# A recurrent stage (RWKV, 64 turns on one core): the same operations in another order on TensorE, ScalarE, GpSimd and VectorE

**Trace summary.** How to read it: one execution, slowest core, us unless ns; L and a number is a source line. 1 busy time by engine, 2 the same in 40 slices (tenths; PEclk the granted TensorE clock), 3 DMA queues, 4 the chain that set the end, 5 groups by cost and what they waited for, 6 DMA issues and landing times. The chain is left out here.

```text
span 4925.6 us, 101446 instructions
## 1 busy us (share of the span) xinstructions
PE 4365.6 (89%) x37343; PEld 2832.4 (58%) x37343; DVE 3533.1 (72%) x5243; ACT 3137.7 (64%) x5627; POOL 1980.0 (40%) x2268
## 2 busy tenths in 40 slices
PE   8999788989879987888888888879989989999888
PEld 6767556657667762333333333457666767777565
DVE  7978776667763348999999996663348976666747
ACT  6878676667764346778777787673347854444356
POOL 4445354124327742444444443027744422222327
PEclk9999899999989998999999999989999999999999
DMA  2000000000021131000000000221130000000110
GB/s 104 2 2 3 2 1 1 1 13 3 3 73 52 52 97 36 0 1 1 0 0 1 1 1 0 57 84 53 53 99 19 3 2 1 2 2 2 55 54 35
DMA packets 123883, 119.27 MB, mean 24 GB/s; under 512 B 19472, under 2 KB 103952, under 8 KB 122640
## 3 DMA queue, kind: packets, MB, share of 16 engines
q1 hardware_dynamic: 106000, 77.11, 5.1%
q0 software_dynamic: 17408, 35.69, 2.5%
HBM read 82.34 MB, written 30.41 MB: 23 GB/s over the span
## 5 line engine op out<-in xcount | busy, mean ns | idle before, releaser
L1759 POOL DMA_INDIRECT L_ffn_xg<-L_ffn_xrows,L_ffn_take x272 | 263.3, 968 | 282.7 <-DVE L_ffn_take L2054 200.5
L2944 POOL TENSOR_TENSOR L_xattn_E<-L_xattn_E,L_xattn_rz 128x1024 f32<-128x1024 f32 x64 | 123.8, 1934 | 470.0 <-DVE L_xattn_rz L3164 470.0
L1823 PEld LDWEIGHTS L_ffn_ps<-L_ffn_early_down,L_ffn_mT 128*128 128x128 f32 x1904 | 248.4, 191 | 105.1 <-issue 78.0
L1765 POOL DMA_INDIRECT L_ffn_yrows<-L_ffn_yo,L_ffn_put x272 | 268.3, 987 | 99.8 <-issue 58.5
L2262 PE MATMUL L_attn_ps<-L_attn_rl,L_attn_wcv 128*128 128x512 f32 x512 | 238.5, 609 | 51.4 <-ACT L_attn_rl L2402 51.4
L1803 PE MATMUL L_ffn_ps<-L_ffn_up,L_ffn_xT 128*128 x544 | 258.3, 557 | 21.0 <-issue 8.6
L1823 PE MATMUL L_ffn_ps<-L_ffn_early_down,L_ffn_mT 128*128 x1904 | 259.5, 276 | 2.5 <-DVE L_ffn_yo L2084 1.3
L2247 PE MATMUL L_attn_ps<-L_attn_mix,L_attn_wck 128*128 128x512 f32 x512 | 247.0, 605 | 2.0 <-DVE L_attn_xw L2641 0.2
L1913 ACT ACTIVATE L_ffn_mT<-L_ffn_ps 128x512 f32<-128x512 f32 x136 | 81.2, 597 | 236.0 <-PE L_ffn_ps L1812 236.0
L2473 POOL TENSOR_TENSOR L_attn_rl<-L_attn_rl 128x1024 f32<-128x1024 f32 x64 | 128.3, 2005 | 256.1 <-ACT L_attn_rl L2398 256.1
L2073 DVE TENSOR_TENSOR L_ffn_m<-L_ffn_b,L_ffn_ps 128x512 f32<-128x512 f32 x136 | 93.6, 688 | 187.7 <-PE L_ffn_ps L1803 187.7
(11 more groups left out here) (619 smaller groups left out, 13676.7 us busy)
## 6 DMA issues: line engine op xcount, KB each, us to landing
L_ffn_row_hot<-L_ffn_yrows SPq DMA_DIRECT2D x32, 256.0 KB, 2.9
L_ffn_col_hot<-L_ffn_yrows SPq DMA_DIRECT2D x32, 256.0 KB, 3.3
L_ffn_w<-in_L_ffn_e_W SPq DMA_DIRECT2D x32, 256.0 KB, 4.1
L_ffn_xrows<-L_ffn_xtok SPq DMA_DIRECT2D x42, 192.0 KB, 2.1
L_ffn_xg<-L_ffn_xrows,L_ffn_take POOLq DMA_INDIRECT x272, 2.5
L_ffn_yrows<-L_ffn_yo,L_ffn_put POOLq DMA_INDIRECT x272, 2.3
main_x<-in_xT SPq DMA_DIRECT2D x8, 512.0 KB, 8.0
main_ctx<-in_ctxT SPq DMA_DIRECT2D x4, 1024.0 KB, 11.5
```

What stands on the lines that cost most here:

```text
L1759: pool.indirect_dma_start(xg[t % RING][:], None, xrows, bass.IndirectOffsetOnAxis(ap=take[:, t:t + 1], axis=0)) \
L1765: pool.indirect_dma_start(yrows, bass.IndirectOffsetOnAxis(ap=put[:, t:t + 1], axis=0), yo[t % RING][:], None).then_inc(scattered[t % RING ...
L1823: g = pe.matmul(ps[1][:, 3, 0:P], mT[u][0:rows[a], a * P:(a + 1) * P], down[a][:, bass.ds(at, P)], start=(a == 0), stop=(a == FT - 1))
L2944: pool.tensor_tensor(E[u][:, j], E[u][:, j], rz[u][:, j].rearrange("p (a o) -> p a o", o=1).to_broadcast([P, 8, P]), ALU.mult).then_inc(no ...
```

**Old kernel.**

| | us |
|---|---|
| median of three runs | 4930.34 |
| the profiled execution, its own time | 4927.41 |
| its span, first to last instruction | 4925.6 |
| the touched stage in the span, about | 1860 to 3113 |

**Computes.**

```python
for l in range(4):
    h = layer_norm(x, ln1_w[l]); prev = time_shift(h)
    k = (h * mix_k[l] + prev * (1 - mix_k[l])) @ k_w[l].T
    v = (h * mix_v[l] + prev * (1 - mix_v[l])) @ v_w[l].T
    r = sigmoid((h * mix_r[l] + prev * (1 - mix_r[l])) @ r_w[l].T)
    x = x + (r * wkv_scan(k, v, time_decay[l], time_first[l])) @ o_w[l].T
    h = layer_norm(x, ln2_w[l]); prev = time_shift(h)
    kk = (h * cmix_k[l] + prev * (1 - cmix_k[l])) @ ck_w[l].T     # 128 -> 512
    vv = square(relu(kk)) @ cv_w[l].T                             # 512 -> 128
    rr = sigmoid((h * cmix_r[l] + prev * (1 - cmix_r[l])) @ cr_w[l].T)
    x = x + rr * vv
return layer_norm(x, lnf_w)
```

**Change tried.** All places in the tables are new. No step is added, removed or altered, and no wait. VectorE's `prepare` (weights of the next layer, three times in all) moves too, and so do the end turns' steps.

```diff
@@ tensor
-   (-0.5, variance1), (21.2, keys), (30.9, values), (37.7, receptance), (50.8, output),
-   (56.3, variance2), (62.2, hidden 0), (61.4, receptance2),
-   (67.2, hidden 1), (76.3, contract 0), (76.5, contract 1), (77.5, centred)
-   end turns: (8.8, variance1), (21.5, end_sum), (25.3, end_variance2)
+   (6.3, variance1), (24.1, keys), (33.9, values), (39.6, receptance), (54.6, output),
+   (59.1, variance2), (69.8, hidden 0), (71.9, receptance2),
+   (72.9, hidden 1), (81.4, contract 0), (82.2, contract 1), (82.3, centred)
+   end turns: (17.9, variance1), (30.9, end_sum), (36.1, end_variance2)
@@ scalar
-   (-23.0, square1), (12.2, half_mixed_r), (0.9, half_mixed_k), (-2.4, rstd1), (24.2, exp_r), (28.2, ln_r),
-   (29.5, ln_denominator), (17.3, exp_ab), (22.0, exp_g), (32.8, reciprocal), (39.3, square2), (41.3, rstd2),
-   (45.2, half_mixed), (43.0, half_mixed_r2), (50.8, rectified 0), (59.3, squared), (56.4, rectified 1),
-   (49.2, exp_rr), (57.0, ln_rr), (57.3, sigmoid_rr)
+   (-21.5, square1), (12.7, half_mixed_r), (1.5, half_mixed_k), (-2.9, rstd1), (23.7, exp_r), (29.1, ln_r),
+   (30.0, ln_denominator), (18.4, exp_ab), (22.3, exp_g), (32.6, reciprocal), (38.7, square2), (41.0, rstd2),
+   (45.2, half_mixed), (43.9, half_mixed_r2), (51.5, rectified 0), (57.4, squared), (56.8, rectified 1),
+   (58.1, exp_rr), (59.3, ln_rr), (59.5, sigmoid_rr)
@@ gpsimd
-   (13.9, denominator), (19.5, denominator_r), (22.7, quotient), (30.4, normal2), (41.5, squared)
+   (7.7, denominator), (10.1, denominator_r), (10.9, quotient), (16.1, normal2), (30.6, squared)
@@ vector
-   (7.0, normal1), (21.9, mix_r), (10.5, mix_key), (29.7, clamp_r), (22.0, running_max), (23.3, exponents_ab),
-   (25.6, exponent_g), (26.8, clamp_g), (25.7, weighted), (28.6, scan_den), (34.6, scan_num), (34.6, bonus),
-   (34.8, numerator), (44.6, residual1), (55.2, mix_k), (54.2, mix_r2), (57.2, clamp_rr), (71.1, gated), (73.6, residual2)
-   prepare: -8.5; end turns: (9.8, normal1), (26.9, end_close)
+   (10.7, normal1), (26.3, mix_r), (12.2, mix_key), (34.9, clamp_r), (19.0, running_max), (23.7, exponents_ab),
+   (24.7, exponent_g), (27.8, clamp_g), (31.7, weighted), (29.9, scan_den), (35.4, scan_num), (36.2, bonus),
+   (39.9, numerator), (47.5, residual1), (56.3, mix_k), (56.0, mix_r2), (66.2, clamp_rr), (73.1, gated), (74.8, residual2)
+   prepare: -0.4; end turns: (15.1, normal1), (31.2, end_close)
```

More of the change, by code:

```diff
@@ L2293, in _ @@
             interleaved((0, TURNS, 0, PERIOD, (
-                            (-0.5, variance1), (21.2, keys), (30.9, values), (37.7, receptance), (50.8, output),
[L2295 to L2298, removed]
+                            (6.3, variance1), (24.1, keys), (33.9, values), (39.6, receptance), (54.6, output),
+                            (59.1, variance2), (69.8, lambda m: hidden(m, 0)), (71.9, receptance2),
+                            (72.9, lambda m: hidden(m, 1)), (81.4, lambda m: contract(m, 0)),
+                            (82.2, lambda m: contract(m, 1)), (82.3, centred))),
+                        (TURNS, NT, END, END_PERIOD, ((17.9, variance1), (30.9, end_sum), (36.1, end_variance2))))
         @block.scalar
@@ L2437, in _ @@
             interleaved((0, TURNS, 0, PERIOD, (
-                            (-23.0, square1), (12.2, half_mixed_r), (0.9, half_mixed_k), (-2.4, rstd1), (24.2, exp_r), (28.2, ln_r),
[L2439 to L2443, removed]
+                            (-21.5, square1), (12.7, half_mixed_r), (1.5, half_mixed_k), (-2.9, rstd1), (23.7, exp_r), (29.1, ln_r),
+                            (30.0, ln_denominator), (18.4, exp_ab), (22.3, exp_g), (32.6, reciprocal),
+                            (38.7, square2), (41.0, rstd2), (45.2, half_mixed), (43.9, half_mixed_r2), (51.5, lambda m: rectified(m, 0)), (57.4, squared),
+                            (56.8, lambda m: rectified(m, 1)),
+                            (58.1, exp_rr), (59.3, ln_rr), (59.5, sigmoid_rr))),
+                        (TURNS, NT, END, END_PERIOD, ((-5.0, square1), (1.8, rstd1), (13.3, end_square2), (19.0, end_rstd2))))
         @block.gpsimd
@@ L2475, in _ @@
             pool.wait_ge(w_steps, 1)
-            staggered(TURNS, PERIOD, (13.9, denominator), (19.5, denominator_r), (22.7, quotient), (30.4, normal2),
-                      (41.5, squared))
+            staggered(TURNS, PERIOD, (7.7, denominator), (10.1, denominator_r), (10.9, quotient), (16.1, normal2), (30.6, squared))
         @block.vector
@@ L2649, in _ @@
             interleaved((0, TURNS, 0, PERIOD, (
-                            (7.0, normal1), (21.9, mix_r), (10.5, mix_key), (29.7, clamp_r), (22.0, running_max), (23.3, exponents_ab),
[L2651 to L2655, removed]
+                            (10.7, normal1), (26.3, mix_r), (12.2, mix_key), (34.9, clamp_r), (19.0, running_max), (23.7, exponents_ab),
+                            (24.7, exponent_g), (27.8, clamp_g), (31.7, weighted), (29.9, scan_den), (35.4, scan_num),
+                            (36.2, bonus), (39.9, numerator), (47.5, residual1), (56.3, mix_k), (56.0, mix_r2),
+                            (66.2, clamp_rr),
+                            (73.1, gated), (74.8, residual2))),
+                        (1, NL - 1, PERIOD, PERIOD, ((-0.4, prepare),)),
+                        (TURNS, NT, END, END_PERIOD, ((15.1, normal1), (31.2, end_close))))
 def padded_attention(nc, k, d, col, early, ahead):
```

**Estimate beforehand.** A ring of waits through several engines, 18.13 us a turn, bounds the kernel. 60 x (18.13 - 16.21) = 115, plus 6 from fill and drain, off 4927.4 gives 4806, median 4809 us; range 4773 to 4880.

**After the run.** The kernel now needs 2.6% less time.

| | before | after |
|---|---|---|
| median of the runs | 4930.20 us (4 runs) | 4800.23 us (4 runs, 4794.15 to 4803.23) |
| the profiled execution, its own time | 4927.41 us | 4802.65 us |
| its span | 4925.6 us | 4800.8 us |
| gated to gated, mean of turns 0 to 60 | 18.13 us | 16.04 us |

The ratio of the times is 0.9735, with a 95% interval of 0.9718 to 0.9752: 130 us faster. In the profiled executions the touched stage went from 1254.67 to 1116.73 us (from its first instruction on ScalarE to the next part's first), which is 137.9 less, while the rest of the program took 13.2 us more in this profile: 5.4 ahead of the stage and 7.8 behind it. No instruction was changed there. A sample is the window of 1560 us ahead of the stage, where TensorE has nearly the same number of matmuls (13719 and 13708) but is 5.5 us longer busy.

What follows compares the result with a forecast made beforehand.

Steps and rivals of the forecast that it cites:

- The old ring: Waits through several engines closing the old 18.13 us turn; ScalarE's squared stood behind rstd2 in queue order, not in need.
- `mix_key`'s excess: On VectorE, mix_key takes 2.38 us instead of 0.74 beside GpSimd's squared; the 1.64 was claimed off the ring.
- The excess of `exponents_ab`: On VectorE, its instruction takes 1.25 us instead of 0.74; the 0.51 was claimed to lie on the ring.
- TensorE bounds the new turn, 15.73 with one wait: TensorE's new order: if nothing on the way is late, it waits once a turn, for gated; a turn takes 15.73 us.
- The other meetings: GpSimd's quotient, squared, normal2 and denominator beside VectorE steps; quotient loses up to 0.5, scan_num delayed 0.4 to 0.6, off path.
- The one collision: GpSimd's denominator_r issues at 1.24, VectorE's mix_k at 1.27; hidden-0 comes 0.48 us late, so a turn takes 16.2.
- rival A: No collision: VectorE's mix_k goes ahead of denominator_r, a turn takes 15.73 us, 4780 us in all; chance 0.23.
- rival C: VectorE becomes the bound at 16.7 to 17.7 us a turn through more meetings with GpSimd; 4865 us; chance 0.23.
- Fill and drain, -6: Before the first gated and behind turn 60: -6 us in all, from +5 to -12.
- The sum: 60 turns x (18.13 - 16.21) = 115, and 6, is 121 us off 4927.4: 4806; median 2.9 above, so 4809.
- The rule on the pipe's emptying: On VectorE, next instruction starts only when the pipe is empty; would cost some 1.6 us more, turn about 17.2.
- Rivals D and E: D: output ahead of hidden-1 closes a slower ring, 4968 us, chance 0.07; E: another 18.1 ring, 4930 us, chance 0.05.

Runs made afterwards that it cites:

- The run with the narrow product: Changed kernel with GpSimd's denominator_r on 8 of 512 columns, the sum for the other columns left out: 4772.20 us, ratio 0.9679.

**Why the prediction was right.**

- *The old ring and what cuts it*: right. ScalarE's table alone brings 1.40 of 2.09 us, and taking `mix_key`'s excess away brings nothing, as I had read from the 0.78 of idle time ahead of `gated`. The excess of `exponents_ab` was counted on the ring with its full 0.51; at most 0.25 of it was there.
- *TensorE bounds the new turn, 15.73 with one wait*: right. Where the collision is away, the turn is 15.71; where it is not, `hidden` 0 has a second wait of 0.19. The other meetings stayed off the path, as forecast: `quotient` lost 0.38 and `scan_num` 0.26 (I had up to 0.5, and 0.4 to 0.6), and neither shows in the turn.
- *The one collision, denominator_r ahead of mix_k, 0.48*: the mechanism is right, the size was a little off: `denominator_r` issued 0.06 ahead of `mix_k` (I had 0.03), `mix_k` took 1.77 (1.75 by the earlier trace rows), and the turn lengthened by 0.43. The term was mis-sized by 0.05, since `mix_k` ends at 3.04 behind `gated`, not 3.07, and `hidden` 0 starts at 3.78. The run with the narrow product shows that this meeting is the whole price.
- *Rule of the Trainium skill, SBUF — State Buffer, section "Who interferes with whom"* (the first to issue holds the pair): the traces agree in both directions for `mix_k` and `denominator_r`. 0.06 ahead gives GpSimd its plain 1.28 and VectorE 1.77; 0.07 behind gives 1.80 and 0.74.
- *The collision in every turn*: wrong for 12 of 60. I took ScalarE's queue from one turn and missed that two of its steps are tied in the table. This made the forecast and rival A both true, each for a part of the turns. Mean 16.04 instead of 16.21, 10.4 us over 60 turns. It could have been seen beforehand: 23.7 + 35.8 is 59.5.
- *VectorE not the bound (rival C)*: right. It idles 1.15 us ahead of `gated`; `exponents_ab` and `mix_key` took 0.73 and 0.72, `scan_num` 1.47.
- *Fill and drain, -6*: off by half. The fill went from 61.8 to 55.2 (-6.6) and the drain from 103.05 to 97.50 (-5.6), -12.2 in all, the end of my bounds. The last three spacings went from 62.08 to 54.10, and the end turns gave 2.4 back.
- *The sum*: 60 x (16.21 - 16.04) and 6.2 more from fill and drain are 16.6 of the 16.7 us by which the stage (-137.9) went beyond the forecast (-121.2). The rest of the program took 13.2 us more in this profile, which is why the profiled execution came out only 3.4 below its forecast of 4806; why it did is open, and was not tried. That the two nearly cancel is luck. The median came out 9 below 4809, since I had put it 2.9 above the profiled execution and it lay 2.4 below.
- *The rule on the pipe's emptying, Trainium skill, VectorE: DVE Perf Modes, section "The DRAIN you can't avoid"*: by my estimate its first half would have made VectorE bound the turn at about 17.2. At 16.14 with 1.15 idle the trace goes against that, and 0.74 instructions still start 0.66 apart.
- *Rivals D and E*: not here. D's wait, `output` for `quotient`, does appear when TensorE's table is used without the others, where it is 3.31 us a turn.

**What to carry to other kernels.**

Find the ring and cut it first: ScalarE's table, in which a step moves ahead of a wait that it does not need, brought 1.40 us a turn; the one meeting with GpSimd on the path cost 0.43, and 2.2 us of contention off the ring were worth nothing. Where the queue of one engine is reordered, the others' must follow: the same table of TensorE that gains 0.46 us a turn with ScalarE's and VectorE's costs 5.4 with ScalarE's alone (22.12 against 16.73). When everything is near the bound, compute the issue times of two engines that share operands to a few hundredths, look for ties in the sort, and put an independent product of the bounding engine behind the one that feeds a wait; with two more places moved this was worth 53 us here.

**What the runs showed of the hardware that I had not expected.**

- A plain tensor_scalar on one SBUF operand (`clamp_g`, 0.41 us) is held off by GpSimd as well: 2.07 us when GpSimd's product of 1.89 issued 0.10 ahead of it. I had counted two SBUF operands only.
- Taking work away made the kernel slower by 1%, mostly over a clock that fell to 0.60 and 0.54 in 22 of 60 turns, behind waits of 0.74 and 1.06 us, although TensorE was busy for 86% of the stage (730 of 850 us). The other 38 turns had the same waits and kept their clock.
- How little decides. The earlier trace rows had shown that GpSimd gets the operands between two VectorE instructions that follow each other 0.66 us apart. A lead of 0.06 us over the second one is enough (48 turns after), and a lag of 0.07 turns the order round (twelve).
